# GpSimd's place in the step of a state-space main loop: its wait for y's low half taken out

## The diff under test

GpSimd's wait for `y_lo` of step p-3 at the head of its step is deleted. Its three operations, their order and every other wait stay as they are; `o_lo` still waits for its raw weights and for `o_hi`, and the sum of squares for ScalarE's squares.

```
@@ main_loop, gpsimd, step(g, j, A, T, U, O) @@
                     root(og)
                 if isinstance(g, int) and p == 8 * GROUPS + 1:
                     add_squares(*lag(g, j, 3))
-                elif O:
-
-                    reach(pool, S["y_lo"], p - 2)
                 if U:
                     ug, uj = lag(g, j, 2)
                     n = 8 * ug + uj
```

## The computation

```
proj = hidden_states @ in_proj_w.T                 # gate, x, B, C, dt
gate, xBC, dt = jnp.split(proj, ...)
xBC = silu(conv1d(xBC) + conv_b)                   # 4 taps along the sequence
y = _ssd(x, B, C, D, dt, dt_bias)                  # chunked scan, exp(decay) masked to the past
yg = y * silu(gate)
rstd = rsqrt(mean(square(yg) per group) + EPS)     # 8 groups of 1024 channels
out = (yg * rstd) * norm_w
return out @ out_proj_w.T
```

## Baseline

| | before |
|---|---|
| time, median of 3 | 961.3 us |
| profiled execution: time / span | 963.51 us / 961.6 us |
| granted TensorE clock, mean | 0.985 |
| PE busy | 918.4 us (96%) |
| DVE (VectorE) busy | 821.6 us (85%) |
| ACT (ScalarE) busy | 606.2 us (63%) |
| POOL (GpSimd) busy | 341.8 us (36%) |

### Profiler output for the unedited kernel

One profiled execution on the slowest core, in us unless ns is written; L12 is line 12 of the kernel. 1 busy time (PEld: TensorE's weight loads), 2 busy tenths in 40 slices (PEclk: granted clock), 3 DMA queues, 4 the chain that ended last, 5 costly groups with the idle time before them and its releaser, 6 DMA issues. The chain is left out here.

```text
span 961.6 us, 16954 instructions
## 1 busy us (share of the span) xinstructions
PE 918.4 (96%) x4926; PEld 716.3 (74%) x4926; DVE 821.6 (85%) x1186; ACT 606.2 (63%) x1201; POOL 341.8 (36%) x303
## 2 busy tenths in 40 slices
PE   6999899999999999999999999999999988889996
PEld 5787677777777777777777777777777767767774
DVE  5998798889888888988888898888889887888885
ACT  6765766767776776777677677767767735222332
POOL 1332214233322423332242333334233356344543
PEclk9999999999999999999999999999999989989999
DMA  8741254444444455354445434444543320400001
GB/s 269 244 132 55 88 180 137 158 172 132 155 169 136 133 160 165 131 156 166 136 136 167 155 131 156 171 131 144 157 159 133 109 68 11 118 1 1 1 1 44
DMA packets 99176, 121.80 MB, mean 127 GB/s; under 512 B 8535, under 2 KB 75135, under 8 KB 99005
## 3 DMA queue, kind: packets, MB, share of 16 engines
q1 hardware_dynamic: 99133, 121.27, 38.9%
HBM read 119.81 MB, written 1.44 MB: 126 GB/s over the span
## 5 line engine op out<-in xcount | busy, mean ns | idle before, releaser
L41 PE MATMUL bank<-x_hi,w_hi 128*128 128x512 f32 x580 | 229.4, 396 | 15.7 <-DVE x_lo L458 7.8
L679 DVE SCALAR_TENSOR_TENSOR m_v<-bank,conv_w,m_v 128x510 f32<-128x510 f32 (+2 forms) x240 | 178.7, 745 | 65.2 <-ACT m_v L967 46.5
L1144 POOL TENSOR_TENSOR m_o_lo<-m_raw_o,m_o_hi 128x512 fp32r<-128x512 f32 x64 | 83.6, 1306 | 409.4 <-DVE m_y_lo L1038 399.2
L41 PE MATMUL bank<-x_hi,w_lo 128*128 128x512 f32 x580 | 228.1, 393 | 0.0
L41 PE MATMUL bank<-x_lo,w_hi 128*128 128x512 f32 x580 | 228.0, 393 | 0.0
L41 PEld LDWEIGHTS bank<-x_hi,w_hi 128*128 128x128 f32 x580 | 109.9, 189 | 40.9 <-DVE x_lo L458 7.8
L910 ACT ACTIVATE m_ex<-csb,ncs_tok 128x256 f32<-128x256 f32 x256 | 127.7, 499 | 14.7 <-DVE m_sc L994 14.3
L41 PEld LDWEIGHTS bank<-x_lo,w_hi 128*128 128x128 f32 x580 | 109.8, 189 | 23.9
L41 PEld LDWEIGHTS bank<-x_hi,w_lo 128*128 128x128 f32 x580 | 109.6, 189 | 23.5
L994 DVE TENSOR_TENSOR m_sc<-m_ex,cb 128x1536 f32<-128x1536 f32 x64 | 112.5, 1758 | 2.4 <-ACT m_ex L912 2.4
L41 PE MATMUL bank<-m_o_hi,m_y_hi 128*128 128x512 f32 x256 | 106.4, 416 | 0.0
(11 more groups left out here) (234 smaller groups left out, 1664.8 us busy)
## 6 DMA issues: line engine op xcount, KB each, us to landing
raw_main<-in_w_main SPq DMA_DIRECT2D x66, 512.0 KB, 6.0
csb<-cs_rows SPq DMA_DIRECT2D x64, 512.0 KB, 3.8
csb<-cs_rows SPq DMA_DIRECT2D x64, 256.0 KB, 5.3
m_raw_o<-in_w_out SPq DMA_DIRECT2D x64, 256.0 KB, 6.0
raw<-in_w_side SPq DMA_DIRECT2D x17, 256.0 KB, 4.8
m_xs<-in_ctx_t SPq DMA_DIRECT2D x8, 256.0 KB, 5.1
k_t<-in_q_dn SPq DMA_DIRECT2D x8, 256.0 KB
feat<-in_ctx_tok SPq DMA_DIRECT2D x2, 768.0 KB, 9.7
```

Source lines behind the costliest of these rows:

```text
L41: ins = nc.tensor.matmul(out, w, x, start=first and n == 0, stop=last and n == len(pairs) - 1, skip_group_check=extra)
L679: return nc.vector.scalar_tensor_tensor(out=v3[:, :, k:], in0=p3[:, :, 0:SEQ - k], scalar=w, in1=v3[:, :, k:], op0=ALU.mult, op1=ALU.add)
L1144: nc.gpsimd.tensor_tensor(o_lo[:, uj % 2, :], raw_o[:, uj % 2, :], o_hi[:, uj % 2, :].bitcast(F32), ALU.subtract).then_inc(S["o_lo"], 1)
```

## Timing with the edit

The edit cost 4.2% of the run time.

| | before | after |
|---|---|---|
| time, median of 4 runs each, same chip | 962.73 us | 1001.66 us |
| ratio to before, 95% interval | | 1.0415 [1.0395, 1.0435] |
| span of the profiled execution | 961.6 us | 999.0 us |
| granted TensorE clock, mean | 0.985 | 0.992 |
| DVE busy | 821.6 us | 912.3 us |

A forecast was written before the change was run, and what follows sets the result against it. TensorE paces the loop before the change, VectorE after it: 1.9 us per step more, 115 us over 61 steps, less 55 to 60 us absorbed, gives 961.3 + 57 = 1018 us, range 963 to 1036.

The forecast's parts named there:

- What bounds the loop: Main loop: TensorE sets the pace at about 10.3 us a step; VectorE idles 45.1 us before its first convolution tap.
- Nothing is gained by starting early: GpSimd's o's low half starts at 443.2 instead of 446.73 in the step shown, but nothing waits for that product early.
- What collides, and for how long: GpSimd meets score product, weights' and y's low halves; two-SBUF-input operations exclude each other for whole instructions, e.g. 2.37 against 1.75 us.
- Who is served next: After the score product: GpSimd, delaying weights' low half 1.28 us; otherwise VectorE, only y's low half delayed 0.6 us, about 963 us.
- The sum: Whole kernel: 115 us added to VectorE, 55 to 60 absorbed, giving 961.3 + 57 = 1018 us.
- the added VectorE time: Loop: weights' low half held back 1.28 us, y's about 0.6 us; 1.9 us per step, 115 us over 61 steps.
- The absorbed part: Loop: idle time in front of the taps and a little more absorb about 55 to 60 us of VectorE's added time.

## Looking back

### Why the prediction was right, and which term was too large

**The main cause.** With its wait for y's low half gone, GpSimd reads SBUF while VectorE wants to run operations with two SBUF inputs. The two exclude each other for whole instructions (in an ordinary step the weights' low half takes 2.32 instead of 1.22 us), VectorE loses 96.0 us in the loop, and as it had only 51.3 us of waits there that could shrink, it becomes the bound: 38.9 us more. With the wait in place and 95 us of harmless work given to VectorE, the kernel was 36.4 us slower, so VectorE's lost time alone accounts for nearly all.

**What bounds the loop.** The prediction said TensorE sets the pace and VectorE has 45.1 us of idle time in front of its first tap. Right: that idle time is gone after the change, and TensorE's waits for VectorE rose from 3.7 us to 28.0 us.

**Nothing is gained by starting early.** Right: o's low half became ready earlier, and no wait of before had been for it.

**What collides, and for how long.** The prediction read from two rows of before that whoever is in first holds the other for the rest of its instruction. Right in the ordinary steps of the trace: o's low half waited for the score product (2.04 instead of 1.28 us), the weights' low half for it (2.32 instead of 1.22 us), y's low half for the sum of squares (1.17 instead of 0.74 us), and operations with a PSUM input kept their time. The two places of before that the prediction went by, each with both partners, the one that was in first above:

```profile
119.43 1.29 POOL L1144 TENSOR_TENSOR m_o_lo<-m_raw_o,m_o_hi 128x512 fp32r<-128x512 f32 x1 [1.63 <-ACT m_o_hi L949]
119.97 2.37 DVE L994 TENSOR_TENSOR m_sc<-m_ex,cb 128x1536 f32<-128x1536 f32 x1
...
767.58 1.75 DVE L994 TENSOR_TENSOR m_sc<-m_ex,cb 128x1536 f32<-128x1536 f32 x1
767.77 2.71 POOL L1144 TENSOR_TENSOR m_o_lo<-m_raw_o,m_o_hi 128x512 fp32r<-128x512 f32 x1 [4.39 <-DVE m_y_lo L1038]
```

The Trainium skill, "SBUF — State Buffer", section "Who interferes with whom", states as a rule what collides: a VectorE instruction with two SBUF inputs contends with a GpSimd instruction that reads SBUF, one with at most one such input (outside the two-port modes) does not. The trace agrees, 2284 ns in the mean against 1229 for the one kind, 674 against 679 ns for the gate.

**Who is served next.** This was the branch between about 1018 and about 963 us: when the score product ends, does waiting GpSimd come next, or VectorE's following instruction? GpSimd does; the weights' low half is longer by 1.06 us in the mean. With o's low half alone in front of the wait, it took 2185 ns, nearly the same, and the kernel 978.98 us. When GpSimd was instead held until the weights' low half was written, that operation kept its 1230 ns, and the kernel took 969.3 us.

**The sum.** The term that was mis-sized is the added VectorE time: 1.28 us for the weights' low half and 0.6 us for y's, 1.9 us a step and 115 us in all, was forecast; 96 us came. Per ordinary step the weights' low half lost 1.10 us and y's low half 0.43 us. GpSimd lets go a little before the end of its row: in the step at 440 us the weights' low half ended at 444.57 and needs 1.22 us, so it ran from 443.35, while the row of o's low half ends at 443.50; y's low half ran from 445.53, while the row of the sum of squares ends at 445.71. That takes 0.15 to 0.18 us off each of the two collisions. The rows of before had it too: the score product at 119.97 needs 1.75 us of its 2.37, so it ran from 120.59, while the row of o's low half ends at 120.72. At a group's end the loss fell elsewhere than forecast: there o's low half got in ahead of the score product (2.80 instead of 1.75 us), the mask held the weights' low half (2.11 instead of 1.22 us), and y's low half kept its 0.74 us.

The absorbed part, "55 to 60 us", was 96.0 - 38.9 = 57 us, but not all of it was idle time of VectorE. The two waits that vanished give 51.3 us, and some 3 us more by an estimate: each of the 42 taps that had waited now begins about 0.08 us before the row in front of it ends. The last 3 us lie behind the loop, where no operation was changed. The loop's end is marked by the last row of `m_ms`, where VectorE takes up the mean square of a group (the second of the two start times; before, then after):

```profile
L1022 DVE TENSOR_SCALAR m_ms<-bank x8: 160/161/163, 211.4 to 777.2; 128x4 f32<-128x4 f32 x8
L1022 DVE TENSOR_SCALAR m_ms<-bank x8: 160/160/163, 214.7 to 817.8; 128x4 f32<-128x4 f32 x8
```

Up to there the change costs 40.6 us. In the kernel with 95 us of other work on VectorE that row starts at 817.6, 40.4 us later than before. The granted TensorE clock in the loop is 1.00 of full speed in all three. From there to the end, before took 184.4 us at a mean granted clock of 0.93, after 181.2 us at 0.96 and the kernel with the other work 180.4 us at 0.95. What set the clock there was not asked. That the forecast's 57 us was met to the microsecond is in part luck. With 96 in place of 115 the forecast's own sum would have given 1000 us instead of 1018.

**How the absorption works.** Three sizes of loss were tried on this loop, and the cost bends rather than breaks. With GpSimd held until the weights' low half, VectorE lost 44.7 us and the kernel 5.9; with only o's low half early, 66.7 us and 15.6; with the whole change, 96.0 us and 38.9. (Up to the last `m_ms`, in one profiled execution each, the costs are 8.4, 15.0 and 40.6 us.) Beyond 67 us, four fifths of each further microsecond arrives at the end (23.3 of 29.3). The lengths of the eight steps of one group (the one that begins at about 460 to 480 us) say why. From first tap to first tap, in us:

| step | before | 44.7 us lost | 66.7 us lost | 96.0 us lost |
|---|---|---|---|---|
| across a group's end | 13.28 | 13.93 | 14.34 | 15.22 |
| the next | 9.30 | 9.88 | 10.17 | 10.60 |
| the one after | 9.80 | 9.81 | 10.19 | 10.62 |
| each of the other five | 10.30 to 10.38 | 10.30 to 10.38 | 10.18 to 10.38 | 10.60 to 10.67 |

In the first two, VectorE had no wait at the first tap before, in the third 0.63 us, in the others 1.1 to 1.2 us. An ordinary step loses 1.53 us by the change and has 1.2 to give (1.13 and the 0.08 of the overlap), so it grows by 0.3. With 66.7 us lost, an ordinary step loses 1.1 us, less than that, and VectorE, late from the group's end, makes up for it at 10.18 us a step. Of the 5.6 us by which the whole change lengthens the group, 4.1 come from the first three steps.

### What to carry to other kernels

A wait that looks idle, on an engine that bounds nothing, can be what keeps its reads away from a busier engine's two-input SBUF operations; before such a wait is taken out, lay the released instructions over the other engine's timeline and mark which operations there read two operands from SBUF and which have one in PSUM. Price the collision by whole instructions, subtract the idle time of the engine that is hit, step by step and not as one pool, and only what is left moves the time. If an earlier start is wanted at all, release the engine behind the last long two-input operation: here that cost 5.9 us rather than 38.9, and still gained nothing, as nothing had waited for it.

### What the runs showed of the hardware that was not expected

- When both engines wanted SBUF back to back, they took turns: in the step of after at 440 us, score product, o's low half, weights' low half, sum of squares, y's low half, mask were served in just this order, each waiting for the one before. Neither engine kept the access for its next instruction. The step is typical: its 2.04, 2.32, 2.26, 1.17 and 1.55 us, from o's low half on, are within 0.02 us of the medians over the loop.
- The mask, an affine select with one input, takes part as well. At the end of a group it was issued during the score product (2.80 us, itself held by o's low half), and the weights' low half behind it took 2.11 us. From the timeline of after:

```profile
484.54 1.30 POOL L1141 TENSOR_TENSOR m_o_lo<-m_raw_o,m_o_hi 128x512 fp32r<-128x512 f32 x1
484.65 2.80 DVE L994 TENSOR_TENSOR m_sc<-m_ex,cb 128x1536 f32<-128x1536 f32 x1
486.02 2.39 POOL L670 TENSOR_SCALAR_AFFINE_SELECT csb<-csb 128x1024 f32<-128x1024 f32 x1 [0.18 <-POOLq L1169]
...
487.37 2.11 DVE L985 TENSOR_TENSOR w_lo<-raw_main,w_hi 128x1024 fp32r<-128x1024 f32 x1
```

- An instruction held in this way counts as busy in the profile. GpSimd's busy time rose by 127 us and VectorE's by 91 with no more work done; it is the mean of one instruction, held against its shortest, that gives it away.
